# Second-phase transposes moved from TensorE to the DMA engines

**Profiler page.** One profiled execution on the slowest core, in us unless ns is written; L12 is line 12 of the kernel. 1 busy time (PEld: TensorE's weight loads), 2 busy tenths in 40 slices (PEclk: granted clock), 3 DMA queues, 4 the chain that ended last, 5 costly groups with the idle time before them and its releaser, 6 DMA issues.

```text
span 1641.0 us, 30184 instructions; the slowest of 8 cores (1620.5 to 1641.0 us)
## 1 busy us (share of the span) xinstructions
PE 1531.4 (93%) x8738; PEld 683.5 (42%) x8738; DVE 1069.8 (65%) x1957; ACT 840.3 (51%) x2476; POOL 742.9 (45%) x675
## 2 busy tenths in 40 slices
PE   3899947989999999999999999999999999999997
PEld 2444413434444444444444444444444444444442
DVE  4586725864688468855885588647874788457743
ACT  5554523644556446644565456545653556455641
POOL 2476614553444344533543454435443454354434
PEclk9899977999999999999999999999999999999998
DMA  9999998781453035412541155215430453044201
GB/s 286 285 330 316 302 216 180 201 178 22 161 196 118 16 114 197 140 40 99 186 142 64 62 183 168 78 40 180 168 103 28 159 187 116 1 141 163 95 1 65
DMA packets 65896, 234.99 MB, mean 143 GB/s; under 512 B 8068, under 2 KB 8325, under 8 KB 61960
## 3 DMA queue, kind: packets, MB, share of 16 engines
q1 hardware_dynamic: 60968, 222.54, 41.0%
q0 software_dynamic: 4768, 10.52, 4.4%
HBM read 206.25 MB, written 38.28 MB: 149 GB/s over the span
## 4 chain that ended last, share of the span: by engine, by line
PE 65%; DMA 8%; DVE 8%; issue 7%; POOL 6%; SPq 3%; ACT 3%; DVEq 1%; POOLq 0%; ACTq 0%
PE ps_f L829 21%; PE ps_f L810 12%; PE ps_f L801 12%; PE ps_m L874 6%; POOL p_sb L680 4%; PE ps_s L775 4%; DMA wgut<-scr_gu 3%; PE ps_t L842 3%; DVE negm L917 3%; DMA cin<-wq_f 2%; PE ps_m L858 2%; DMA xa_f<-x_attn 2%; PE ps_e L411 2%; SPq L330 2%; PE ps_o L411 2%
## 5 line engine op out<-in xcount | busy, mean ns | idle before, releaser
L1021 ACT ACTIVATE p_sb<-ps_s,negm 128x256 bf16<-128x256 f32 x1024 | 476.3, 474 | 394.7 <-DVE negm L917 392.9
L680 POOL TENSOR_TENSOR p_sb<-p_sb,rl 128x1024 bf16<-128x1024 bf16 x256 | 479.1, 1892 | 18.7 <-POOL rl L674 0.4
L801 PE MATMUL ps_f<-xn_fm,wgut 128*128 128x512 bf16 x1536 | 371.6, 385 | 23.4 <-DMA wgut<-scr_gu 23.4
L810 PE MATMUL ps_f<-xn_fm,wgut 128*128 128x512 bf16 x1536 | 365.5, 381 | 0.0
L917 DVE TENSOR_REDUCE negm<-ps_s 128x2 f32<-128x512 f32 x512 | 328.2, 683 | 51.6 <-PE ps_s L775 49.6
L829 PE MATMUL ps_f<-wdT,h_sb 128*128 128x512 bf16 x1536 | 354.5, 381 | 4.7 <-DMA wdT<-wd_i 4.7
L674 POOL TENSOR_TENSOR rl<-rz,lamc 128x8 f32<-128x8 f32 x128 | 26.6, 208 | 727.3 <-DVE rz L924 727.3
L1040 ACT ACTIVATE tnh<-ps_f,zbias 128x512 f32<-128x512 f32 x256 | 175.8, 687 | 225.6 <-PE ps_f L829 200.1
L801 PEld LDWEIGHTS ps_f<-xn_fm,wgut 128*128 128x128 bf16 x1536 | 135.8, 98 | 204.2 <-issue 71.1
L829 PEld LDWEIGHTS ps_f<-wdT,h_sb 128*128 128x128 bf16 x1536 | 142.7, 98 | 170.5 <-issue 20.2
L967 DVE SCALAR_TENSOR_TENSOR g_sb<-tnh,ps_f 128x512 f32<-128x512 f32 x64 | 44.0, 688 | 254.3 <-ACT tnh L1040 254.3
(11 more groups left out here) (85 smaller groups left out, 1126.9 us busy)
## 6 DMA issues: line engine op xcount, KB each, us to landing
wgut<-scr_gu SPq DMA_DIRECT2D x192, 512.0 KB, 3.5
cin<-wgu_i SPq DMA_DIRECT2D x20, 1024.0 KB, 13.5
xw<-x_ffn SPq DMA_DIRECT2D x32, 512.0 KB, 5.3
out<-xw SPq DMA_DIRECT2D x32, 512.0 KB, 3.1
xc<-x_ffn SPq DMA_DIRECT2D x28, 512.0 KB, 5.3
scr_gu<-cout SPq DMA_DIRECT2D x20, 512.0 KB, 14.1
xa_f<-x_attn SPq DMA_DIRECT2D x17, 512.0 KB, 12.9
q_sb<-scr_q SPq DMA_DIRECT2D x17, 512.0 KB, 5.3
```

What stands on the lines that cost most here:

```text
L680: e.tensor_tensor(p4, p4, rl[:, (u // 2) % 4, i:i + 4].unsqueeze(2).to_broadcast([128, 4, 256]), ALU.mult).then_inc(s_sc, 1)
L801: ins = e.matmul(ps_f[gate_use(i) % 3][:], wgut[i % 3][:, k, :], xn_fm[grp % 2][:, k, :], start=(k == 0), stop=(k == 7))
L810: ins = e.matmul(ps_f[(gate_use(i) + 1) % 3][:], wgut[i % 3][:, 8 + k, :], xn_fm[grp % 2][:, k, :], start=(k == 0), stop=(k == 7))
L1021: ins = e.activation(p_sb[u % 4][:, h, p, :], ps_s[(2 * u + h) % 3][:, p, :], AF.Exp, bias=negm[:, u % 4, i:i + 1], scale=1.0, accum_out=z ...
```

**Old kernel.**

| | before |
|---|---|
| time, median of 3 runs | 1639.54 us |
| profiled execution, its own time | 1643.02 us |
| its span on the slowest core (8 cores: 1620.5 to 1641.0) | 1641.0 us |
| PE busy | 1531.4 us (93%) |
| VectorE busy | 1069.8 us (65%) |
| ScalarE busy | 840.3 us (51%) |
| GpSimd busy | 742.9 us (45%) |
| granted TensorE clock, mean of the cores | 0.976 to 0.990 |
| chain that ended last, PE's share | 65% |
| DMA, hardware queue: packets, MB, share of 16 engines | 60968, 222.54 MB, 41.0% |

**Computes.**

```python
xn = _layernorm(x)
q1, q2 = rope(xn @ Wq1), rope(xn @ Wq2)          # 16 heads
k1, k2 = rope(xn @ Wk1), rope(xn @ Wk2)          # 2 groups, head h uses group h % 2
v = xn @ Wv
a = softmax(q1 k1 / 8) v - lam * softmax(q2 k2 / 8) v     # per window of 256 keys
s = a.reshape(...)[:, :L] @ Wout + bout
h = silu(xn @ (w_gate / 127).T) * (xn @ (w_up / 127).T)   # hidden 3072
g = silu(h @ (w_down / 127).T)
out = x + s * g
```

**Change tried.** Both kinds of TensorE transposes of the second phase, their PSUM tile `ps_t`, and the VectorE evictions are gone. SyncE issues a DMA transpose of each unit's `d_sb` (128x512, bf16, 128 KB; 256 of them) and of each normalised chunk `xn_tm` (128x1024, bf16, 256 KB; 28 of them), from SBUF to SBUF, in its one queue with the loads and stores. `values` waits for the four DMA transposes of its units; `combine` waits for the DMA transpose of four units before, which reads the same `d_sb` buffer; the first gate of a group waits for the DMA transposes of x.

```diff
+                    def transpose_d(u):
+                        qd, c = divmod(u, 4)
+                        e.wait_ge(s_A, u + 1)
+                        if c == 0 and qd >= 2:
+                            e.wait_ge(s_av, qd - 1)
+                        e.dma_start_transpose(out=dT_sb[qd % 2][:, c],
+                                              in_=d_sb[c][:].rearrange("p h k -> p (h k)")).then_inc(s_dt[c], 16)
+
+                    def transpose_x(c):
+                        e.wait_ge(s_xe, c + 1)
+                        e.dma_start_transpose(
+                            out=xn_fm[(c // 4 + 1) % 2][:, :, (c % 4) * 128:(c % 4 + 1) * 128],
+                            in_=xn_tm[:]).then_inc(s_xv[c % 2], 16)
...
+                        if 4 <= s < NU + 4:
+                            transpose_d(s - 4)
+                        if s - 5 in LN_AT:
+                            transpose_x(LN_AT[s - 5])
...
-                            e.wait_ge(s_xv, 4 * grp)
+                            e.wait_ge(s_xv[0], 16 * 2 * grp)
+                            e.wait_ge(s_xv[1], 16 * 2 * grp)
...
-                    def transposes(u):
-                        v = u // 2
-                        e.wait_ge(s_A, u + 1)
-                        if u % 2 == 0 and v >= 1:
-                            e.wait_ge(s_Te, v)
-                        for h in range(2):
-                            for kb in range(2):
-                                ins = e.transpose(ps_t[:, kb, h, u % 2, :],
-                                                  d_sb[u % 4][:, h, kb * 128:(kb + 1) * 128], ident_sb[:])
...
-                        e.wait_ge(s_Te, 2 * qd + 2)
+                        for c in range(4):
+                            e.wait_ge(s_dt[c], 16 * (qd + 1))
                         for kb in range(2):
                             for g in range(2):
-                                ins = e.matmul(ps_m[64 * g:64 * g + 64, :],
+                                ins = e.matmul(ps_m[64 * g:64 * g + 64, :].rearrange("p (c t) -> p c t", t=128),
                                                v_tm[:, n + kb, 64 * g:64 * g + 64],
-                                               dT_sb[qd % 2][:, kb, g, :, :].rearrange("p a b -> p (a b)"),
+                                               dT_sb[qd % 2][:, :, 2 * g + kb, :],
                                                start=(kb == 0), stop=(kb == 1))
...
-                    def x_transposes(c):
-                        e.wait_ge(s_xe, c + 1)
-                        for k in range(8):
-                            ins = e.transpose(ps_mx[:, k, :], xn_tm[:, k * 128:(k + 1) * 128], ident_sb[:])
...
                     def combine(u):
                         e.wait_ge(s_sc, u + 1)
                         if u >= 4:
-                            e.wait_ge(s_T, u - 3)
+                            e.wait_ge(s_dt[u % 4], 16 * (u // 4))
...
-                    def evict_T(v):
...
-                    def evict_x(c):
...
                             if c >= 1:
-                                e.wait_ge(s_xt, c)
+                                e.wait_ge(s_xv[(c - 1) % 2], 16 * ((c - 1) // 2 + 1))
                             e.activation(xn_tm[:], xc[:], AF.Identity,
```

More of the change, by code:

```diff
@@ L106 @@
 SHARED.update({s: ("op", j) for s, j in OUT_AT.items()})
-SHARED.update({s + 5: ("xt", c) for s, c in LN_AT.items()})
-assert len(SHARED) == NU // 4 + 2 * NT + 4 * (NGRP - 1)
+assert len(SHARED) == NU // 4 + 2 * NT
 _order = sorted(SHARED)
@@ L590, in build_nc @@
         s_xe = mksem("s_xe")
-        s_xt = mksem("s_xt")
-        s_xv = mksem("s_xv")
+        s_xv = [mksem(f"s_xv{i}") for i in range(2)]
         s_ga = mksem("s_ga")
@@ L604, in build_nc @@
         s_A = mksem("s_A")
-        s_T = mksem("s_T")
-        s_Te = mksem("s_Te")
+        s_dt = [mksem(f"s_dt{i}") for i in range(4)]
         s_av = mksem("s_av")
@@ L637, in build_nc @@
             d_sb = [sb2(f"d_sb{i}", [128, 2, 256], BF16) for i in range(4)]
-            dT_sb = [sb2(f"dT_sb{i}", [128, 2, 2, 4, 128], BF16) for i in range(2)]
+            dT_sb = [sb2(f"dT_sb{i}", [128, 4, 4, 128], BF16) for i in range(2)]
             a_sb = [sb2(f"a_sb{i}", [128, 8, 128], BF16) for i in range(3)]
@@ L642, in build_nc @@
             ps_s = [ps2(f"ps_s{i}", [128, 2, 256], F32) for i in range(3)]
-            ps_t = ps2("ps_t", [128, 2, 2, 2, 128], BF16)
             ps_m = ps2("ps_m", [128, 512], F32)
-            ps_mx = ps_m[:].bitcast(BF16).rearrange("p (k t) -> p k t", t=128)
             def gate_use(i):
@@ L833, in down @@
                                 ins.then_inc(s_ga, 1)
-                    def transposes(u):
-                        v = u // 2
-                        e.wait_ge(s_A, u + 1)
-                        if u % 2 == 0 and v >= 1:
-                            e.wait_ge(s_Te, v)
-                        for h in range(2):
-                            for kb in range(2):
-                                ins = e.transpose(ps_t[:, kb, h, u % 2, :],
-                                                  d_sb[u % 4][:, h, kb * 128:(kb + 1) * 128], ident_sb[:])
-                                if h == 1 and kb == 1:
-                                    ins.then_inc(s_T, 1)
                     def shared_free(s):
@@ L850, in shared_free @@
                         kind, idx = SHARED_PREV[s]
-                        e.wait_ge({"av": s_ae, "op": s_pr, "xt": s_xv}[kind], idx + 1)
+                        e.wait_ge({"av": s_ae, "op": s_pr}[kind], idx + 1)
                     def values(qd):
                         n = qd // 4
-                        e.wait_ge(s_Te, 2 * qd + 2)
+                        for c in range(4):
+                            e.wait_ge(s_dt[c], 16 * (qd + 1))
                         for kb in range(2):
                             for g in range(2):
-                                ins = e.matmul(ps_m[64 * g:64 * g + 64, :],
+                                ins = e.matmul(ps_m[64 * g:64 * g + 64, :].rearrange("p (c t) -> p c t", t=128),
                                                v_tm[:, n + kb, 64 * g:64 * g + 64],
-                                               dT_sb[qd % 2][:, kb, g, :, :].rearrange("p a b -> p (a b)"),
+                                               dT_sb[qd % 2][:, :, 2 * g + kb, :],
                                                start=(kb == 0), stop=(kb == 1))
@@ L878, in project_out @@
                                 ins.then_inc(s_ow, 1)
-                    def x_transposes(c):
-                        e.wait_ge(s_xe, c + 1)
-                        for k in range(8):
-                            ins = e.transpose(ps_mx[:, k, :], xn_tm[:, k * 128:(k + 1) * 128], ident_sb[:])
-                            if k == 7:
-                                ins.then_inc(s_xt, 1)
                     for s in range(NEND):
@@ L894, in _ @@
                                 down(d_index(s), 0)
-                        if 4 <= s < NU + 4:
-                            transposes(s - 4)
                         if s < NST:
@@ L906, in _ @@
                                 values(idx)
-                            elif kind == "op":
+                            else:
                                 project_out(idx)
-                            else:
-                                x_transposes(idx)
                 @blk.vector
@@ L947, in gate_out @@
                         e.scalar_tensor_tensor(g, ps_m[:], C_DOWN, g, ALU.mult, ALU.mult).then_inc(s_pr, 1)
-                    def evict_x(c):
-                        e.wait_ge(s_xt, c + 1)
-                        e.tensor_copy(xn_fm[(c // 4 + 1) % 2][:, :, (c % 4) * 128:(c % 4 + 1) * 128],
-                                      ps_mx).then_inc(s_xv, 1)
                     def gate_in(s):
@@ L987, in _ @@
                                 gate_out(idx)
-                            elif kind == "xt":
-                                evict_x(idx)
                         if s - 2 in LN_AT:
@@ L1006, in _ @@
                             gate_in(s)
-                        if s % 2 == 1 and 5 <= s < NU + 5:
-                            evict_T((s - 5) // 2)
                         if is_m(s):
```

**Estimate beforehand.** The prediction took TensorE to bound the second phase: 56 us of unit transposes, 14 of x and 13.7 of eviction waits, together 84 us, gave 1556 us; with some 20 us given back it forecast 1575 us, range 1553 to 1780.

**Effect.** New time over old: 0.9757, so faster.

The kernel takes 1600.26 us with the change, the median of four executions, against 1638.4 us before: a ratio of 0.9757, 95% interval 0.9725 to 0.9788. One execution of the four, with half of the cores at a lower clock throughout, took 1841.91 us; the ratio leaves it out, as later times and ratios do with such executions.

The account below looks back on a forecast made before the run.

Parts of the forecast that it names:

- the price of a transpose on TensorE: Second phase, TensorE's stream: a unit's four transposes occupy 0.22 us, so removing them saves 256 x 0.22 = 56 us.
- the chunks of x and the evictions: Second phase: removing x's transposes saves 28 x 0.5 = 14 us, and transposes' waits for VectorE's eviction another 13.7 us.
- the throughput sum: DMA engines, per group of 32 steps: beside 53 us of DMA work, transposes hide up to about 1.4 us each.
- 84 us over the whole phase: Second phase: predicted gain from unit transposes (56 us), x transposes (14 us) and eviction waits (13.7 us) together.
- 20 us given back in late products: Second phase: some 20 us of the predicted gain was expected to be lost again in late products.

**Why the prediction was right in kind and too large in size.**

**The main cause of the gain.** TensorE was the bound and gapless, and the transposes stood in its stream. Without them a group of 32 steps takes 162.7 us instead of 171.2, six groups 51 us less in the mean of the cores. The timeline shows it: in a hidden step without a chunk of x the gate, up and score matmuls are the same, the slot of the transposes is gone, and the step takes 3.88 us instead of 4.11. With the first group's transposes alone put back on TensorE, that group took what it took before the change (192.8 against 193.6 us), and the later ones stayed at 162.9.

**The main cause of what is missing.** In the first group the DMA transposes meet the 24 loads of w_down on the DMA engines, and the tiles of the gate and up weights come late: on the slowest core TensorE waited 40.0 us for them instead of 23.4, and in the mean of the cores the group took 207.1 us instead of 193.6. With 23 of the 24 loads left out of both kernels, the same comparison gave 175.3 against 178.4 us. The kernel with TensorE transposes in the first group and DMA transposes in the others took 1586.6 us against the 1600.26 of the change.

**Right: the price of a transpose on TensorE.** 0.22 us per unit was forecast from the matmul starts; hidden steps went from 4.11 to 3.88 us and down steps shrank by 0.22 us (steps averaged over groups 2 to 7 of core 7).

**Half right: the chunks of x and the evictions.** 14 us for x and 13.7 us of waits for the eviction were counted, 3.5 us per group together. A steady group shrank by 8.5 us, of which 32 x 0.22 are 7.1, so these two brought 1.4. The steps with a chunk of x lost 0.27 to 0.45 us beyond the 0.22; others gained new waits of 0.1 us or so, for ScalarE's exponentials (4.2 us in 12 waits after 380 us) and VectorE's gate product (3.2 us in 6).

**Right in its limit, off in its price: the throughput sum.** It said that a group's transposes hide if 128 KB cost under 1.4 us of the engines; they cost some 1.08 us, and from 700 to 1300 us TensorE is busy 593.82 of 600 us, as before (593.91). The price had been taken to be nearer 0.4 us, that of large packets, than 5.5 us, that of 512 small pieces at a large packet's price each. The transposes do go in small pieces, 544 packets for 128 KB, but a piece cost about 1.08 x 16 / 544 = 0.03 us of one engine and not 0.17. Nothing in the trace of before told that, so it was in part luck that the price stayed under the limit. With each unit transpose issued twice a group was 3.3 us longer; the sum, 53 us of loads + 56 x 1.08 = 113 us for hidden steps that take 108, would have 5.

**Wrong: that all eight groups behave like the steady one.** The sum took 84 us over the whole phase, with 20 us given back in late products. The loads beside which the transposes must hide were read from a window of 700 to 1300 us, where the engines are a third busy. From 220 to 400 us the same trace had GpSimd's queue at 40.3% and the hardware queue at 30.1%, and TensorE already waited 23.4 us for weights in the first group. The 53 us of engine time (29.6% of 180) that were left there give little room to a group's transposes, 40 x 1.08 = 43 us. By the cores' means, the first group gave +13.5 us where the sum counted -10.5, which is 24 us. Groups 2 to 7 gave 51 us of 63, and the last one 4.0 of 10.5; together 42 us are missing. The 20 us set aside cover about half of them by luck, for late products were the wrong place: TensorE waited for transposed tiles 7.3 us in all, of which 4.1 us in the drain after the last step, where nothing is left to cover the transfer and the gain shrank to 4.0 us.

**Open: how the collision delays the tiles.** The trace shows SyncE 15.5 us in the issue of one transpose, with a weight load behind it, and that looks like the cause. With the weights issued from ScalarE at the same point of the step, TensorE waited 21.3 us for weights instead of 33.3 (means of the cores), but the first group took 223.2 us, longer still. The waits moved to the transposed tiles (14.3 us), which still came from SyncE's queue, and to VectorE's gate product (13.8 us). So weight loads behind a hanging issue are not the whole cause. How much of the loss is the engines' time, how much the order in SyncE's queue, and how the engines divide themselves among queues stays open.

**What to carry to other kernels.**

Where TensorE is the bound, a transpose that moves to the DMA engines gives back its slot in the matmul stream and little more: 0.22 us for a 128x512 tile here, 7.1 of the 8.5 us that a steady group gained. Ask for room on the DMA engines stretch by stretch, the start-up above all, and not by the mean of the span; a stretch that loads other things can keep its transposes on TensorE. With the transposes of the first group on TensorE and the others on DMA this kernel took 1586.6 us, against 1600.26 with all on DMA and 1638.4 with none.

**What the hardware showed beyond that.**

- A DMA transpose between SBUF tiles costs far more engine time per byte than a plain load: 121 GB/s of all engines by the estimate from the steady window, against 65.55 MB in 193.8 us, 338 GB/s, for loads and stores. With each unit transpose issued twice, the second cost 0.82 us (160 GB/s). The Trainium skill's page "Advanced Engine Details and Errata", section "X-Bar Transpose (TRN2)", has such transposes as fast as regular DMAs; here they are not.
- It goes in small pieces: issued twice, the 256 unit transposes made 369064 - 229800 = 139264 more packets, 544 each.
- Its issue takes SyncE 1.18 us for 128 KB, and 1.23 us for 256 KB at the least, against 0.32 us for a plain load of 512 KB. Where the w_down loads run beside it the issue itself hangs, as the four transposes of x in the first group show (issue time in ns, min/median/max, first and last start); with one load of w_down the longest of the four was 4.7 us on the slowest core:

```profile
L737 SPq DMA_TRANSPOSE xn_fm<-xn_tm x4: 1232/3870/15506, 255.7 to 341.0; - x4
```

- A late weight tile costs twice: after a wait TensorE can run at the lower level of its granted clock. The windows 220 to 400 us, before and then after (us of the window, PE, PEld, DVE, ACT, POOL busy, granted clock, DMA share, GB/s):

```profile
220.00:400.00 180.00, 149.33 (x805) 64.18 (x804) 104.30 (x187) 84.79 (x276) 75.47 (x80) 0.90 0.71 158
```

```profile
220.00:400.00 180.00, 130.04 (x578) 49.94 (x577) 87.47 (x156) 74.43 (x244) 67.47 (x72) 0.85 1.05 175
```

The granted clock of the stretch is 0.85 instead of 0.90. After a wait of 7.31 us eight matmuls took 3.57 us in place of 1.89, at a granted clock of 0.50 (233.4 to 236.9 us), which is the level of 1.2 GHz:

```profile
233.36 3.57 PE L815 MATMUL ps_f<-xn_fm,wgut 128*128 128x512 bf16 x8 [7.31 <-DMA wgut<-scr_gu]
```

The DMA share above 1 counts packets of several queues side by side.
